# More constant matmuls at two points of a delta-rule scan on eight cores

## The diff under test

`FILL_CROSSED[1]` goes from 3 to 6: three more constant matmuls at phase 1 of every super, behind `correct` and ahead of `cross_super`. `FILLS[5]` goes from 4 to 6: two more at the end of phase 5, ahead of the first `correct_super`, in the supers without queries (0 to 7). That makes 16 x 3 + 8 x 2 = 64 more. Nothing else moves.

```diff
@@ -868,8 +868,8 @@
         FILL_START, FILL_CROSS = 8, 3
-        FILLS, FILLQ = (4, 0, 5, 0, 5, 4, 0, 3), (4, 0, 5, 0, 5, 5, 2, 5)
-        FILL_CROSSED, FILL_TURN, FILL_UPDATES = {1: 3, 3: 2}, 1, (0, 1)
+        FILLS, FILLQ = (4, 0, 5, 0, 5, 6, 0, 3), (4, 0, 5, 0, 5, 5, 2, 5)
+        FILL_CROSSED, FILL_TURN, FILL_UPDATES = {1: 6, 3: 2}, 1, (0, 1)
```

## The program it belongs to

```python
def step(S, inp):                      # 16 heads, S is 128 x 128 for each
    q_t, k_t, v_t, a_t, b_t = inp
    sk = jnp.einsum('ndq,nq->nd', S, k_t)
    err = sk - v_t
    S = S * a_t[:, :, None] - (b_t[:, None] * err)[:, :, None] * k_t[:, None, :]
    o_t = jnp.einsum('ndq,nq->nd', S, q_t)
    return (S, o_t)
```

## Baseline

| | before |
|---|---|
| median of 3 runs | 1143.5 us (1135.74 to 1148.54) |
| the profiled execution | 1138.9 us, span 1137.2 us |
| spans of the 8 cores | 1110.6 to 1137.2 us |
| mean granted TensorE clock of the 8 cores | 0.929 to 0.949 |
| the scan, of the span | about 460 to 1010 us |
| PE busy, slowest core | 949.4 us (83%) |
| DVE busy | 861.3 us (76%) |
| constant matmuls (L1265) | x480, 143.9 us |

### Its profile

The page is one execution under the profiler, slowest core; times in us unless marked ns, Lnnn a source line. Parts: engine busy times, 40 slices in busy tenths (PEclk is TensorE's granted clock), DMA queues, the critical chain, the costliest instruction groups (busy, mean ns, idle before and its releaser), DMA issues. The chain is left out here.

```text
span 1137.2 us, 16100 instructions; the slowest of 8 cores (1110.6 to 1137.2 us)
## 1 busy us (share of the span) xinstructions
PE 949.4 (83%) x4493; PEld 605.9 (53%) x4493; DVE 861.3 (76%) x2280; ACT 556.2 (49%) x1519; POOL 673.1 (59%) x751
## 2 busy tenths in 40 slices
PE   1567677779999996589888888899899999889898
PEld 1223223348888885146555555556555655545484
DVE  4999999858888886567999898888888778762210
ACT  4988888346666563344555455444444334301110
POOL 6576767245555551556677777877898788631000
PEclk9989989879999998567999899999999889989999
DMA  3423231122839565733566457546447525119300
GB/s 93 166 78 108 69 105 66 47 73 93 240 134 247 163 172 143 208 106 112 150 160 156 134 164 215 191 163 221 150 131 226 183 93 158 75 33 357 152 1 18
DMA packets 117752, 157.93 MB, mean 139 GB/s; under 512 B 5808, under 2 KB 97040, under 8 KB 111904
## 3 DMA queue, kind: packets, MB, share of 16 engines
q1 hardware_dynamic: 115648, 138.55, 39.7%
q10 hardware_dynamic: 2016, 18.35, 4.9%
HBM read 129.97 MB, written 26.92 MB: 138 GB/s over the span
## 5 line engine op out<-in xcount | busy, mean ns | idle before, releaser
L1347 ACT ACTIVATE sc_X<-sc_pX,sc_mask 64x16 f32<-64x16 f32 (+4 forms) x768 | 138.7, 274 | 93.3 <-PE sc_pC L1181 89.8
L246 POOL TENSOR_SCALAR f_lev<-f_m,f_less,f_half_of 128x1024 uint16<-128x1024 int32 (+2 forms) x102 | 144.2, 1466 | 62.7 <-DVE f_m L358 62.7
L547 POOL TENSOR_TENSOR pr_wl<-ab_w,pr_wh 128x512 fp32r<-128x512 f32 x80 | 103.3, 1303 | 98.5 <-ACT pr_wh L619 98.5
L1265 PE MATMUL sc_pW<-sc_busy 128*128 128x512 bf16 x480 | 143.9, 411 | 15.5 <-DVE sc_avg L1559 15.5
L272 PE MATMUL f_pgu<-f_xnT,f_lev 128*128 128x512 f32 (+1 forms) x176 | 90.4, 673 | 44.2 <-DVE f_lev L381 44.2
L724 DVE SCALAR_TENSOR_TENSOR pr_y<-pr_pp,pr_cw,pr_y 128x511 f32<-128x511 f32 (+1 forms) x144 | 95.0, 660 | 30.9 <-ACT pr_y L646 27.5
L594 PE MATMUL pr_pp<-pr_xh,pr_wl 128*128 128x512 f32 (+2 forms) x320 | 114.3, 357 | 0.0
L594 PE MATMUL pr_pp<-pr_xh,pr_wh 128*128 128x512 f32 (+2 forms) x320 | 111.1, 347 | 0.0
L594 PE MATMUL pr_pp<-pr_xl,pr_wh 128*128 128x512 f32 (+2 forms) x320 | 111.0, 347 | 0.0
L321 ACT ACTIVATE f_lev<-f_m,f_half_of,f_less 128x1024 uint16<-128x1024 int32 (+2 forms) x68 | 92.4, 1462 | 0.1
L916 POOL TENSOR_TENSOR sc_Dp<-sc_Dp,sc_a 128x64 f32<-128x64 f32 (+6 forms) x105 | 79.6, 758 | 18.1 <-DVE sc_WF L1484 5.8
(11 more groups left out here) (226 smaller groups left out, 2367.6 us busy)
## 6 DMA issues: line engine op xcount, KB each, us to landing
sc_Gr<-gk_d SPq DMA_DIRECT2D x64, 448.0 KB, 8.8
ab_w<-in_W ACTq DMA_DIRECT2D x14, 1280.0 KB, 5.9
sc_Gq<-gq_d SPq DMA_DIRECT2D x8, 2048.0 KB, 8.0
sc_Ab<-al_d SPq DMA_DIRECT2D x14, 1024.0 KB, 6.2
sc_b<-b_d SPq DMA_DIRECT2D x16, 512.0 KB, 6.7
f_idx<-in_idx SPq DMA_DIRECT2D x15, 512.0 KB, 4.5
ou_gu<-gu_d SPq DMA_DIRECT2D x1, 5504.0 KB, 34.0
gu_d<-f_lev SPq DMA_DIRECT2D x10, 512.0 KB, 2.9
```

Source lines behind the costliest of these rows:

```text
L246: pool.tensor_scalar(words[:, h::2], m0[u][:, 0:w], less[:, j, h:h + 1], half_of[:, j, 0, h:h + 1], ALU.mult, ALU.add).then_inc(side_done, 1)
L547: pool.tensor_tensor(wl[h % 2][:, i, :, :], w[h % 2][:, i, :, :], wh[h % 2][:, i, :, :].bitcast(F32), ALU.subtract)\
L1265: pe.matmul(pW[:, :], busy[:, 0:P], busy[:, :], start=True, stop=True)
L1347: ins = act.activation(dst[..., n, :], src[..., n, :], ACT.Copy, scale=mask_[:, n:n + 1])
```

## On the chip

The kernel now needs 0.75% less time.

| | before | after |
|---|---|---|
| median | 1139.15 us (1132.71 to 1187.17, 14 runs) | 1132.06 us (1127.79 to 1198.41, 14 runs) |
| ratio after to before, 95% interval | | 0.9925 [0.9898, 0.9953] |
| profiled execution | 1138.9 us | 1129.8 us |
| spans of the 8 cores | 1110.6 to 1137.2 us | 1112.0 to 1128.1 us |
| mean granted clock of the 8 cores | 0.929 to 0.949 | 0.935 to 0.954 |

The kernel became 0.75% faster, some 8.5 us (0.0075 x 1139.15). The ratio leaves out the executions at the upper end of both ranges, in which the cores of a die ran longer at a lower clock.

What follows compares the result with a forecast made beforehand. VectorE's solve chain and TensorE's in-order queue were taken to bound the scan by turns. Costs of 3.5 and up to 1.5 us against 3 to 7 us of clock gained gave about -1 us of 1143.5: 1142 us, in 1132 to 1151.

Steps and rivals of the forecast that it cites:

- What TensorE does at phase 1: Phase 1, all 16 supers: three more products, 0.65 us, fit TensorE's 0.84 us idle time before the outer cross product, almost free.
- The up to 0.1 us for each super: Phase 1, all 16 supers: cost where the weight load no longer hides, up to 1.5 us in the sum.
- The queue at phase 5: Phase 5, eight supers without queries: two more products delay the tile's turn and VectorE's next start by 0.43 us, 3.5 us lost.
- The row read for it, a wait of 0.66 us on VectorE: End of supers without queries: VectorE already waits 0.66 us for the turned tile's product, so TensorE's delay moves its next start.
- What the clock gives back: Phases 1 and 2: filling the phase 1 hole prevents part of the clock's dips, 3 to 7 us gained on the slowest core.
- perhaps half: Share of the slowest core's clock dips that filling the phase 1 hole should prevent, estimated at 3 to 7 us.
- one short dip of 1.2 us: Supers without queries, after the idle at phases 1 and 2: five products took 2.31 us instead of some 1.1.
- The way to the other side: Dips stay or move, extra products run at 1.2 GHz before waiting work: 5 to 8 us lost, 1150 us; no separate chance.

## Looking back

### Why the prediction was wrong

**The main cause.** The kernel is 0.75% faster (ratio 0.9925) because three more constant matmuls at phase 1 keep TensorE's clock at its upper level behind phases 1 and 2 of each super, which is one of the 16 stages of the scan. Before, TensorE was idle for 0.84, 0.29 and 0.43 us within those phases, and in 22 of 120 supers the clock fell right behind them; after, in none of 120. Over eight kernels, each profiled once, the fall is there in 102 of 472 supers without the three products and in none of 488 with them. A fall cost most in the first super: on three cores it came there, on a fourth the clock was down already (on the slowest core it then stood at 1.2 GHz, a granted 0.50, for 22 us), and the super took 38 us on these four instead of 28. On five cores two query supers took 40.4 to 41.6 us instead of 37.4. After, no first super takes more than 30.1 us and no query super more than 39.6. With the phase 1 products alone the ratio was 0.9892 [0.9798, 0.9986] and the time from the scan's first to its last constant product fell from 542.4 to 532.2 us in the mean of the cores; with the phase 5 products alone it rose to 552.3 us. The Trainium skill, "TensorE: Matmul & The Clock Gate", section "A second HAM failure mode: psum-queue depth-cycling", tells of a kernel whose TensorE idles briefly but often between groups of matmuls, and whose clock goes back and forth. The traces agree: in the kernel with the products in the first super only, the clock fell in the second behind three idle times of 0.85, 0.28 and 0.44 us within 2.6 us.

**What TensorE does at phase 1: right.** The three more were said to fit in the 0.84 us hole almost free. It shrank to 0.19 us and the product behind it did not start later. The up to 0.1 us for each super, 1.5 us in sum, had no row behind it and came to nothing: with phase 1 alone undisturbed supers took 27.3 us, and 37.4 us with queries, as before.

**The queue at phase 5: right, its side effect missed.** 0.43 us in each super without queries was forecast; undisturbed ones went from 27.3 to 27.7 us. (The row read for it, a wait of 0.66 us on VectorE, is that of the second group, and it stayed 0.66; the first group's start, which had not waited, now waits 0.42 us, so both moved.) But the clock was also lost more often there: with phase 5 and phase 1 together 14 of the 48 supers that follow the first on the 8 cores took 29.1 to 30.1 us, with phase 1 alone only 2 took over 29 us. The clock fell in phase 3 in six of the 14 and at the end of phase 5, where the six products stand, in eight. The six supers behind the first took 169.9 us together in the mean of the cores with both phases, 165.2 us with phase 1 alone. Of these 4.7 us the queue explains 6 x 0.4 = 2.4; the rest is clock. Why two products more at phase 5 make the clock fall there was not found, nor whether it is the products or the 0.4 us by which they lengthen the super.

**What the clock gives back: the step that failed.** The prediction gave this term 3 to 7 us on the slowest core, as "perhaps half" of the losses, and added it to 3.5 us and up to 1.5 us of cost for a sum near -1 us. It must have come to some 12 us: an estimate from the 8.5 us gained, the 8 x 0.4 = 3.2 us that the queue cost at phase 5, and nothing at phase 1. Two things were wrong. First, the losses were priced by one short dip of 1.2 us in a super without queries. The first super was only named by its clock of 0.56, never priced; the distance between two of its marks (ScalarE's copy of the turned decays, one in each super) would have given 38.3 - 27.9 = 10.4 us against a core that lost least, and two query supers of 40.5 us another 2 x 3.1 = 6.2 us. With its three short dips (1.2 to 1.4 us each) the slowest core had lost some 20 us to the clock, so that even "half" would have been 10. Second, "half" had no row behind it: in these two places nearly all came back, for the fall behind phases 1 and 2 went from 22 supers to none. In the one profile of each kernel, in the mean of the cores, the first super gave 5.1 us (34.1 to 29.0), the query supers 2.4 us, and the supers between took 4.4 us away, a net 3.1 us. The longest scan of a core, from the first to the last constant product, fell from 550.7 to 544.0 us, by 6.7 us where the mean fell by 4.0, for before it belonged to a core with both kinds of loss; and the metric counts the slowest core. The forecast was 1142 against 1143.5 us, a gain of 1.5 us; the measured gain is over five times that. That the measured 1132.06 us still lies at the edge of the stated 1132 to 1151 us is owed to the width of the range.

**The way to the other side** (the falls stay or come elsewhere, and more products run at 1.2 GHz ahead of waiting work) did happen, at phase 5, but was outweighed: in the first super of core 3 the six products there held the queue for 2.14 us, against 1.29 us at full clock.

**Where the gain does not come from.** That the first super alone carries it is what the two traces suggest at first, and it does not hold: with the products in the first super only, the ratio was 1.0019 [0.997, 1.0068]; five cores had a super of 37 us later, super 1, 3 or 4. With only the query supers changed, three cores had it in super 1 too, so its place varies from execution to execution, and that the filled first super moved it is not shown. With the products in the first eight supers the ratio was 0.9921 [0.9889, 0.9953] and none of supers 0 to 6 took over 31.4 us. Nor is it the hole ahead of the outer cross product as such: with the three products behind that product, and the 0.84 us hole left open, the ratio was 0.9877 [0.981, 0.9943] and both kinds of loss were gone. How much of the 0.75% falls to the supers without queries and how much to those with them stays open: with the products in the query supers alone the ratio was 0.99 [0.9827, 0.9973], with those in the first eight 0.9921, and the intervals overlap.

### What to carry to other kernels

Price a fallen clock from the traces of all cores, by the distance between marks that recur in every stage, before judging a change to TensorE's idle times: the slowest core may carry the largest loss, and the time follows that core. Filling idle time in one stage leaves the loss open in the like stages (none of 8 filled supers lost the clock behind phases 1 and 2, 29 of the other 112 did), so fill it in all of them; and put constant products where the queue waits anyway, for ahead of a step that others wait for they cost their full time.

### What the runs showed of the hardware that was not expected

- In the second super of a core the clock fell although TensorE had been busy for 8.55 of the 10 us that ended 0.9 us before the fall: it had been idle three times, 0.85 us at the longest, in the last 2.6 us. With these holes shortened by 0.65 us in sum (ahead of the outer cross product) or by 0.46 us (behind it), the clock never fell behind them, in 488 supers. The same holes didn't bring it down each time: in the kernel before 98 of 120 supers had them and no fall behind them.
- A fall is short or long. Of the 102, 16 lasted 23 or 24 us, three 14 us, and the others 3 to 7 us. In a long one on the slowest core TensorE was busy for 21.19 of 22 us. Why it came back so late isn't shown.
- Two more products, which fill no hole, at the end of one phase brought falls elsewhere in the same supers: outside phases 1 and 2 of the first eight supers there were 15 with the whole change and 26 with the phase 5 products alone, against 2 to 7 in the six kernels without them. A fuller queue isn't by itself a steadier clock.
